# A graph layer on one core: W1's load and split in other groups, one selected tile in the last group, other waits before the dense stages

### What does this kernel compute?

```python
h = relu(layernorm(x))
msg = relu(h[src] + edge_attr @ W_edge + b_edge)      # 20000 x 512
aggr = segment_sum(msg, dst)                          # 1250 x 512
u = (1 + eps) * h + aggr
u = gelu(layer_norm(u @ W1 + b1))                     # 512 -> 1024
u = gelu(layer_norm(u @ W2 + b2))                     # 1024 -> 512
u = layer_norm(h + u)
m = gelu(u @ M1) @ M2
out = x + layer_norm(u + m)
```

### Which lines change?

The loads of W1's four chunks go from the last iterations of the attribute loop to its first four. ACT makes the high parts after groups 4, 6, 8 and 10 in place of groups 33 to 36. ACT computes `apart` and `onehot` of the last group for its one tile in place of four. DVE's copy of the last node set counts in a semaphore of its own, `last_closed`; PE waits for a planned number in `closed` and for `last_closed` in place of `acc_done` at 2, to which ACT's last `neg_shift` instruction added one. DVE makes one of W1's low parts ahead of the copy in place of two, the second behind it, and the third and fourth after the split of the first node tile.

```diff
--- before.py
+++ after.py
@@ -271,6 +271,7 @@
         apart_first_done = sem("apart_first_done")
         apart_extra_done, extra_ready, extra_scattered = (sem(n) for n in ("apart_extra_done", "extra_ready", "extra_scattered"))
         closed, acc_done = sem("closed"), sem("acc_done")
+        last_closed = sem("last_closed")
         halves_open, prefilled = sem("halves_open"), sem("prefilled")
         tile_loaded = [sem("tile_loaded0"), sem("tile_loaded1")]
         turned, lhs_hi_done, lhs_lo_done, product_done, product_read = (
@@ -431,10 +432,11 @@
 
             for m in range(ATTR_PAIRS, NG // 2):
                 refill_attr(m, m % ATTR_PAIRS)
-                if m >= NG // 2 - W1_CHUNKS - 2 and m < NG // 2 - 2:
-                    load_w1(m - (NG // 2 - W1_CHUNKS - 2))
-
-            sp.wait_ge(acc_done, 2)
+                if m < ATTR_PAIRS + W1_CHUNKS:
+                    load_w1(m - ATTR_PAIRS)
+
+            sp.wait_ge(acc_done, 1)
+            sp.wait_ge(last_closed, 1)
             def load_tile(s, i, p):
                 if early(s, i):
                     return
@@ -641,7 +643,7 @@
 
                 if not zero(g.gr):
                     act.wait_ge(onehot_ready, g.gr)
-                for e in range(TPG):
+                for e in range(g.tiles):
                     last = a.activation(apart[:, e, :], iota[:, 0:P], ACT.Square, bias=neg_rel_last[:, ds(g.gr, 1), e:e + 1].rearrange("p a e -> p (a e)"))
                 last.then_inc(apart_done, 1)
 
@@ -650,7 +652,7 @@
                 if not zero(g.gr, RING - 1):
                     act.wait_ge(scattered, g.gr - RING + 1)
                 act.wait_ge(apart_done, g.gr + 1)
-                a.activation(onehot[g.r][:, :, :], apart[:, :, :], ACT.Relu, bias=1.0, scale=-2.0).then_inc(onehot_ready, 1)
+                a.activation(onehot[g.r][:, 0:g.tiles, :], apart[:, 0:g.tiles, :], ACT.Relu, bias=1.0, scale=-2.0).then_inc(onehot_ready, 1)
 
             def select_first(gr, r, number):
 
@@ -743,9 +745,8 @@
             events(-1, word_of(-1))
             for gr in range(NG):
                 group(fixed(gr))
-                c = gr - (NG - 3 - W1_CHUNKS)
-                if 0 <= c < W1_CHUNKS:
-                    w1_high(c)
+                if gr % 2 == 0 and 4 <= gr < 4 + 2 * W1_CHUNKS:
+                    w1_high((gr - 4) // 2)
 
             rest = [word_of(gr) for gr in (NG, NG + 1)]
             for k in range(2):
@@ -1008,6 +1009,7 @@
 
             v.tensor_tensor(general_before[:, :], general_extras[:, :], general_extra[:, :], ALU.subtract)
             v.tensor_copy(plan[:, 0:1, LATE + 3], lo_f[:, 0:1])
+            v.tensor_tensor(plan[:, 1:NG, LATE + 3], run_f[:, 1:NG], extra_f[:, 1:NG], ALU.add)
             onto(plan[:, 0:NG, LATE + 2], run_f[:, :], 4, hi_f)
             link(onto(plan[:, :, SCALAR], ahead_bits[:, :], 2, word_s[:, :]))
 
@@ -1055,15 +1057,12 @@
                                 ALU.subtract).then_inc(w1_lo_done, 1)
 
             w1_low(0)
-            w1_low(1)
             hi = window(field(plan_words(ENG.DVE, NG - 1, LATE + 2)[0], 0, 4))
             bank = bank_of(hi)
             dve.wait_ge(scattered, NG)
             alone(dve)
-            v.tensor_copy(tile(acc, hi), ps_t[0][:, ds(bank, D)]).then_inc(acc_done, 1)
-            dve.wait_ge(acc_done, 2)
-            alone(dve)
-            w1_low(2)
+            v.tensor_copy(tile(acc, hi), ps_t[0][:, ds(bank, D)]).then_inc(last_closed, 1)
+            w1_low(1)
 
 
             def lhs_low(s, i, p):
@@ -1187,6 +1186,7 @@
                 normalize("B", i, p, x, gB, res[p], work[p][:, D:H]).then_inc(out_ready, 1)
 
             lhs_low(0, 0, 0)
+            w1_low(2)
             w1_low(3)
             lhs_low(0, 1, 1)
             for s in range(2):
@@ -1358,6 +1358,7 @@
             lo = window(plan_words(ENG.PE, 0, LATE + 3)[0])
             begin(lo, bank_of(lo + 1))
             begin(lo, bank_of(lo)).then_inc(halves_open, 1)
+            closes = held(plan_words(ENG.PE, NG - 1, LATE + 3)[0], NG * NT + 1)
             for gr in range(NG + 1):
                 step(fixed(gr))
 
@@ -1430,7 +1431,9 @@
                                  (w_hi[1], w_lo[1]), (slice(None), slice(f * D, (f + 1) * D)), f == 0, f == FT - 1)
                 last.then_inc(product_done, 1)
 
-            pe.wait_ge(acc_done, 2)
+            pe.wait_ge(closed, closes)
+            alone(pe)
+            pe.wait_ge(last_closed, 1)
             for p in range(2):
                 turn(0, p, p)
             for s in range(2):
```

### What does the profiler show before the change?

The page is one execution under the profiler, slowest core; times in us unless marked ns, Lnnn a source line. Parts: engine busy times, 40 slices in busy tenths (PEclk is TensorE's granted clock), DMA queues, the critical chain, the costliest instruction groups (busy, mean ns, idle before and its releaser), DMA issues.

```text
span 510.5 us, 7591 instructions
## 1 busy us (share of the span) xinstructions
PE 457.3 (90%) x1917; PEld 340.2 (67%) x1917; DVE 400.0 (78%) x574; ACT 314.1 (62%) x605; POOL 278.6 (55%) x293
## 2 busy tenths in 40 slices
PE   0179999989898989999779999999999989999993
PEld 0036665656565656666458888888888788888882
DVE  6888999998897988998765777779989754752575
ACT  6367777887886979999935556566665662033000
POOL 3577777777777877877103444246654450510332
PEclk9979999999999999999999999999999999999998
DMA  8777877777778788776237222434532140220122
GB/s 289 259 217 232 282 229 230 230 234 255 236 233 274 263 270 275 230 228 192 77 141 273 83 87 117 158 106 148 163 88 64 42 124 1 82 83 0 41 83 82
DMA packets 31430, 85.53 MB, mean 168 GB/s; under 512 B 4592, under 2 KB 4928, under 8 KB 31360
## 3 DMA queue, kind: packets, MB, share of 16 engines
q0 software_dynamic: 12560, 41.17, 26.5%
q1 hardware_dynamic: 18800, 43.51, 25.0%
HBM read 72.07 MB, written 5.24 MB: 151 GB/s over the span
## 4 chain that ended last, share of the span: by engine, by line
PE 37%; POOL 20%; issue 12%; DVE 11%; DMA 9%; ACT 6%; ACTq 2%; SPq 1%; POOLq 0%; DVEq 0%
POOL rows L535 18%; PE ps_u L1223 8%; PE ps_u L1225 8%; PE ps_u L1224 8%; DMA rows<-gather_table,src_idx 6%; DVE z L1024 5%; PE ps_t L1224 4%; PE ps_t L1225 4%; PE ps_t L1223 4%; PE ps_t L1383 2%; DMA b_edge<-in_b_edge 2%; ACT apart L645 1%; DVE work L1092 1%; ACT msg_hi L731 1%; DMA w_raw<-in_W 1%
## 5 line engine op out<-in xcount | busy, mean ns | idle before, releaser
L535 POOL DMA_INDIRECT rows<-gather_table,src_idx x157 | 171.6, 1093 | 53.2 <-issue 43.0
L731 ACT ACTIVATE msg_hi<-z 128x1024 fp32r<-128x1024 f32 (+1 forms) x79 | 82.7, 1047 | 34.2 <-DVE z L1024 34.0
L1032 DVE SCALAR_TENSOR_TENSOR msg_lo<-z,msg_hi 128x1024 fp32r<-128x1024 f32 (+1 forms) x79 | 96.2, 1218 | 4.7 <-ACT msg_hi L731 2.2
L541 POOL TENSOR_TENSOR var_eps<-mv,eps_t 128x1 f32<-128x1 f32 x40 | 21.4, 536 | 143.3 <-ACT squares L790 81.2
L1024 DVE TENSOR_TENSOR z<-ps_u,rows 128x1024 f32<-128x1024 f32 (+1 forms) x53 | 64.0, 1208 | 8.7 <-DMA rows<-gather_table,src_idx 6.8
L1223 PE MATMUL ps_u<-w_hi,lhs_lo 128*128 128x512 f32 x160 | 64.4, 402 | 1.0 <-DVE lhs_lo L1077 1.0
L1225 PE MATMUL ps_u<-w_hi,lhs_hi 128*128 128x512 f32 x160 | 62.6, 391 | 0.0
L1224 PE MATMUL ps_u<-w_lo,lhs_hi 128*128 128x512 f32 x160 | 62.3, 389 | 0.0
L1248 PE MATMUL ps_t<-msg_lo,onehot 128*128 128x512 f32 x149 | 59.7, 400 | 2.4 <-ACT ps_t L690 2.0
L1233 PE MATMUL ps_u<-we_raw,attr_raw 128*128 128x512 f32 x104 | 55.9, 620 | 5.8 <-DVE z L1024 5.7
L1248 PE MATMUL ps_t<-msg_hi,onehot 128*128 128x512 f32 x149 | 58.9, 396 | 0.4 <-issue 0.4
(11 more groups left out here) (167 smaller groups left out, 1033.2 us busy)
## 6 DMA issues: line engine op xcount, KB each, us to landing
attr_raw<-in_attr_t SPq DMA_DIRECT2D x20, 512.0 KB, 4.8
w_raw<-in_W SPq DMA_DIRECT2D x24, 256.0 KB, 3.2
tile_in<-mid SPq DMA_DIRECT2D x10, 512.0 KB, 3.6
res<-in_x SPq DMA_DIRECT2D x20, 256.0 KB, 2.7
xin<-in_x SPq DMA_DIRECT2D x5, 512.0 KB, 6.1
gather_table<-tab SPq DMA_DIRECT2D x5, 512.0 KB, 2.8
out<-work SPq DMA_DIRECT2D x10, 256.0 KB, 2.0
rows<-gather_table,src_idx POOLq DMA_INDIRECT x157, 4.3
```

Of the source, the lines that this page charges most:

```text
L535: g.indirect_dma_start(rows[:, group.r, e % TPG, :], None, gather_table[:, :], bass.IndirectOffsetOnAxis(src_idx[:, e:e + 1].bitcast(u32), ...
L731: a.activation(pair(msg_hi, g, p), summed(g, p), ACT.Relu).then_inc(msg_hi_done, 1)
L1032: v.scalar_tensor_tensor(pair(msg_lo, g, p), summed(g, p), 0.0, pair(msg_hi, g, p).bitcast(f32), ALU.max, ALU.subtract).then_inc(msg_lo_do ...
```

### How fast was the old version?

| what | value |
|---|---|
| time, median of 3 runs | 517.27 us |
| the runs | 515.22, 517.27, 1196.36 us |
| the profiled execution, its own time | 512.33 us |
| its span, first to last instruction | 510.5 us |
| busy share PE / DVE / ACT / POOL | 90% / 78% / 62% / 55% |
| POOL gathers `rows`, line 535 | 157 of 1093 ns, 4.3 us median from issue to landing |
| ACT busy in 200 to 220 us, in 220 to 235 us | 18.66 of 20, 14.36 of 15 us |
| ACT busy in 40 to 60 us; DMA busy share there | 14.72 of 20 us; 0.78 |
| PE busy in 245 to 260 us, granted clock there | 10.60 of 15 us, 0.89 |
| PE busy in 275 to 330 us | 55.00 of 55 us |
| `attr_raw` load, 512 KB | 4.8 us median from issue to landing |

### Did it help?

Run time went down by 1.2%.

| | before | after |
|---|---|---|
| median over all runs | 514.63 us (20 runs) | 508.72 us (20 runs) |
| ratio after to before, 95% interval | | 0.9876, 0.9848 to 0.9905 |
| the profiled execution, its time and span | 512.33, 510.5 us | 509.03, 507.2 us |
| last gather ends | 244.94 us | 246.13 us |
| PE's first transpose of a node tile begins | 261.13 us | 256.08 us |

Ratios and their intervals compare fast executions alone; here that leaves out one run before, of 1196.36 us, and the four longest after, without which the median after is 508.21 us. The ratio is 6.4 us of 514.63 (4.9 to 7.8 us by the interval). The kernel is faster, by less than 2%. In the profiled pair the stretch behind the last gather lost 6.2 us; the gathers themselves ended 1.2 us later, and the dense stages took 1.7 us more, so the span lost only 3.3 us.

A forecast was written before the change was run, and what follows sets the result against it. POOL's gathers were taken to pace most of the edge stage, ACT its last 35 us. Savings of 4.2, 0.9 and 0.7 us (5.8 us), less 0.6 us, took 517.3 to 512.1 us, range 508.5 to 516.0 us.

The forecast's parts named there:

- the sum 517.3 - 5.2 = 512.1 us: Whole kernel: starting time of 517.3 us less a net gain of 5.2 us gives the predicted 512.1 us.
- The base of 517.3 us: Whole kernel before the change: the time of 517.3 us from which the forecast gain was subtracted.
- the forecast gain of 5.2 us: End of the edge stage: savings of 5.8 us together, less 0.6 us put against them.
- ACT set the end of the edge stage: Last 35 us of the edge stage: from 225 us the chain of waits runs on ACT, with W1's four high parts.
- the early groups absorb the work: Groups 4 to 10, ACT busy 14.72 of 20 us: W1's high parts absorbed there, 4.2 us off the end.
- 4.2 us for the high parts: ACT, end of edge stage: W1's four high parts, about 1.04 us each, leave the chain, saving 4.2 us.
- 0.9 us for the one selected tile: ACT, last group: `apart` for one tile in place of four saves three quarters of 1.26 us, 0.9 us.
- 0.7 us for the join: PE before the node tiles: waiting for DVE's copy alone, not ACT's `neg_shift`, saves 0.7 us.
- the 0.6 us held back: Start of dense stage: 0.6 us against the gain, DVE being the nearer limit and PE perhaps waiting for the fourth low part.
- the earlier start: Dense stage, PE busy 55.00 of 55 us: starting earlier should be kept to the end, net 5.2 us.
- The danger that was named: Early groups: W1's 512 KB loads hold up gathers, half of 19.2 us reaching POOL's pace, giving 521.7 us; slower by over 2%: 0.02.
- The likeliest case: Whole kernel: a change within 2%, given a chance of 0.92.
- the first suspect: End of edge stage: the chain of waits on ACT from 225 us, with W1's four high parts, about 1.04 us each.

### Why was the prediction right about ACT and wrong in its sum?

**What failed.** Two terms of the sum 517.3 - 5.2 = 512.1 us. The late loads of W1 stood in it at nothing, and moving them alone saved 4.1 us (ratio 0.9921, 0.9881 to 0.9961). The base of 517.3 us was too high: the kernel before takes 514.63 us over 20 runs. That the forecast gain of 5.2 us still lies inside the measured 6.4 us (4.9 to 7.8 us) is partly luck: the term left out made it too small, and waits that it added up, though they were not separate, made it too large.

**The main cause.** The kernel became 1.2% faster (ratio 0.9876, 0.9848 to 0.9905, some 6.4 us) because W1's four high parts left ACT, and W1's loads left the DMA engines, in the second half of the edge stage (loads issued from 158 to 194 us, high parts made from 225 to 247 us), where ACT had no time to spare at the end. With W1's loads and high parts moved alone, the ratio was 0.9851 (0.9761 to 0.9941) and the stretch from the last gather's end to PE's first transpose 10.19 us, against 16.19 us before and 9.95 us with the whole change; the gathers of that one profile ended 6.7 us late, so the stretch flatters the move, but the ratio says the same. With everything but that move it was 0.9985 (0.9948 to 1.0022). Doubling the four late copies on ACT in the kernel before made it slower by 5.4 us (ratio 1.0105, 1.0026 to 1.0185).

**Right: ACT set the end of the edge stage.** The prediction read this from the chain of waits, which ran on ACT from 225 us with all four high parts in it; a busy share of 62% over the span would not have told it. The Trainium skill says as much in "Perfetto Trace Analysis", section "Optimization Strategy": a kernel can have several regimes, with another engine contended most in each. This case's trace agrees: the chain of the kernel before runs mostly on POOL's gathers from 66 to 195 us, and from 220 to 235 us ACT was busy 14.36 of 15 us.

**Mostly right: the early groups absorb the work.** With one more copy on ACT beside each early high part, the stretch stayed at 9.95 us. The ratio was 0.9923 (0.9888 to 0.9958) against 0.9876, so by the times part of the extra work, an estimated 3.8 us at 0.95 us for each copy, may come through; this stays open.

**Wrong, a term left out: the late loads.** The forecast counted W1's loads only as a danger in the first groups, and gave no reason for putting them at nothing where they stood. Late, they cost too: with the loads alone moved early, the kernel took 510.44 us against 514.20 us (ratio 0.9921, 0.9881 to 0.9961, 4.1 us). A gather beside the last of them, started at 194.99 us, held DVE's `z` for 7.2 us; the same gather in the kernel after took 5.4 us at most. From there on the chain of the kernel before holds no gather: DVE and, from 216 us, ACT set the pace to the end of the edge stage. The lateness thus began 30 us ahead of where the prediction began to read. In the kernel after the chain is back on the gathers at 199.32 us. It is not a fixed price: with four late loads put back into the whole change the stretch grew by only 0.6 us (9.95 to 10.53) and the ratio was 0.9889 (0.9811 to 0.9966). How many us belong to loads and how many to high parts stays open: in the profiled stretches late loads cost 2.85 us with the high parts late (16.19 against 13.34) and 0.6 us with them early, and the times are too wide to tell.

The Trainium skill, "DMA: Bandwidth & Descriptors", section "Issuing engines are not separate DMA queues", states that transfers from SP and GpSimd run on the same 16 DMA engines and interleave. The trace agrees: W1's loads come from SP's queue, and it was POOL's gathers that landed late beside them, 7.2 us after their start at 195 us of the kernel before, and 8.1 us at 48 us of the kernel after; without a load of W1 the same two gathers took 5.4 us at most and 5.3 us.

**Wrong in the traces: the terms did not add.** The prediction put 4.2 us for the high parts, 0.9 us for the one selected tile and 0.7 us for the join (PE's wait before its first transpose, which hung on ACT's last instruction `neg_shift`), and summed them. The move of W1, loads and high parts, gave 7.7 us by its ratio (3.0 to 12.3 us) and 6.0 us of stretch; all the rest alone gave 0.8 us (from 2.7 us faster to 1.1 us slower). These intervals still hold the forecast terms, 4.2 and 1.6 us, so it is the traces that speak against the sum. With W1 moved alone, ACT's `neg_shift` ends before DVE's copy even with the old wait (261.33 against 261.77 us), so the join has nothing left to take, and neither it nor the last `apart` is in the chain, which runs over DVE's `msg_lo` and two of W1's low parts to the copy. All three terms were read from one late engine, and that move ended the lateness for all of them. In the stretch, the rest was worth 0.24 us on top of W1 (10.19 to 9.95), with the reserve made above.

A copy's own price was also a little high: 1.04 us is its duration, but with the copies doubled the second of two adds 0.95 us to the chain, so by this estimate four add 3.8 us and not 4.2 us. The Trainium skill, "ScalarE: Activation LUTs", section "What ACT_TABLE_LOAD costs", says that activations back to back overlap by about 93 ns, which agrees with 1.04 us of duration and 0.95 us in the chain.

**Wrong, in the small: the 0.6 us held back.** W1's fourth low part, made later than before, held up no matmul: the first product's matmuls follow each other without a gap. What did cost there was another thing: the first eight matmuls of the product took 1.4 us more, at half the clock (last part). So the earlier start, which the prediction expected to be kept to the end because PE was busy 55.00 of 55 us, was not kept whole in the profiled pair: PE's first transpose came 5.05 us earlier, the end 3.3 us.

**The danger that was named did not come.** Early loads were to hold up the gathers, by 9.6 us in the worst case. They do delay rows: in the kernel after, a gather issued at 48.36 us held `z` until 56.51 us.

```profile
48.36 8.13 DMA rows<-gather_table,src_idx
56.51 1.24 DVE z L1026
```

The same gather of the kernel before took 5.30 us (chain of waits, kernel before):

```profile
48.90 5.30 DMA rows<-gather_table,src_idx
```

But `z`, 7.38 us behind its gather at the tenth pair of edge tiles against 4.44 us before, was 3.14 us behind at the 25th (before: 3.10 us): the early groups have room to catch up. The last gather ended 1.2 us later than before (246.13 against 244.94 us), but with all of the change except W1's move it ended at 247.00 us, so the traces do not put this on the early loads.

**The starting figure.** The forecast of 512.1 us was 5.2 us off a median of 517.27 us of three runs. Over 20 runs the kernel before has 514.63 us, so 2.6 us of the 3.4 us by which 512.1 exceeds the measured 508.72 us were in the base and 0.7 us in the gain (5.9 us between the medians, 6.4 us by the ratio). The median of three was a poor base: one of the three runs took 1196.36 us, so it was the longer of the other two. The measured time stands at the lower edge of the range of 508.5 to 516.0 us: 508.72 us over all 20 runs, 508.21 us without the four longest, just outside. The likeliest case, a change within 2%, came.

### What carries over to other kernels?

Where the chain of waits sits on one late engine, work of that engine which depends on nothing nearby (weight conversion here) is worth about its price there and less, in the traces here nothing, in a stage with slack: move it and its loads together. Read the chain back to where it last held the pacing engine; here that was 30 us ahead of the first suspect, beside a load that seemed free. Do not add to that move the waits that the same lateness makes further down; ask of each whether it would still end last once the engine is on time. And take the base of an absolute forecast from as many runs as there are: three runs of this kernel missed its median by 2.6 us, two fifths of the change.

### What did the runs show of the hardware that was not expected?

A granted clock of half rate stood at another place after the change. In the kernel before, PE fell to it in the last sums, where it waited on other engines anyway; in the kernel after, in the first product of the dense stages, which PE paces. The stretches of the kernel before (us, busy us by engine with counts, PEclk, DMA share, GB/s):

```profile
252.70:257.10 4.40, 4.11 (x11) 2.58 (x12) 2.88 (x3) 4.40 (x11) 0.00 (x0) 0.65 0.03 6
...
259.30:263.20 3.90, 1.09 (x8) 0.86 (x8) 2.90 (x5) 1.47 (x4) 0.00 (x0) 1.00 0.22 77
263.20:266.00 2.80, 2.80 (x12) 2.33 (x13) 1.68 (x2) 0.00 (x0) 0.00 (x0) 1.00 0.64 227
```

and of the kernel after:

```profile
254.90:258.10 3.20, 1.09 (x8) 0.86 (x8) 2.52 (x4) 1.25 (x3) 0.00 (x0) 0.98 0.25 92
258.10:261.50 3.40, 3.35 (x8) 2.68 (x9) 2.86 (x3) 0.00 (x0) 0.00 (x0) 0.52 0.65 251
```

Before it fell, PE had waited 1.97 us for ACT's `ps_t` in the kernel before; in the kernel after it had idled 1.20 us before the eight short transposes and 0.98 us behind them. A clock of 0.52 over 258.10 to 261.50 us is the lower of the two levels, 1.2 GHz, for nearly all of it. Timeline of the kernel after, engine PE:

```profile
258.15 0.80 PE L1223 MATMUL ps_u<-w_hi,lhs_lo 128*128 128x512 f32 x1 [0.98 <-DVE lhs_lo L1076]
258.74 0.63 PE L1224 MATMUL ps_u<-w_lo,lhs_hi 128*128 128x512 f32 x1
259.17 0.63 PE L1225 MATMUL ps_u<-w_hi,lhs_hi 128*128 128x512 f32 x1
...
261.30 0.44 PE L1224 MATMUL ps_u<-w_lo,lhs_hi 128*128 128x512 f32 x1
```

The eighth matmul begins 3.15 us after the first (261.30 - 258.15), against 1.73 us in the kernel before, whose matmuls there start 0.23 to 0.34 us apart: 1.4 us of the 5.05 us by which the transposes began earlier were given back at once. This is most of the 1.7 us by which the dense stages took longer in the profiled execution after. The other kernels' profiled executions show that it is no single accident. The eighth matmul begins 3.15 us after the first with late loads added to the change and 3.16 us with the early copies doubled, 2.99 us with W1's loads alone early, 2.69 us with W1 moved alone and 2.68 us with all but W1's move; it is 1.73 us only in the kernel before and with its late copies doubled. What decides where the clock falls was not shown.
